# A convolution and a recurrent scan on one core: t is stored into the output as well, and the scan adds y to it there by accumulating transfers

## The chip, the core and the metric

The kernel runs on one core of one Trainium2 chip. The core has five engines with instruction streams of their own: TensorE (PE, with its weight loads shown as PEld), VectorE (DVE), ScalarE (ACT), GpSimd (POOL) and SyncE (SP, which here only issues transfers). Sixteen DMA engines move data between the large memory (HBM, called dram in the code) and the on-chip memory. Engines wait for each other on semaphores. The metric is the device time of one execution in microseconds.

## The reference

A layer of two blocks on x of 16 images, 128 channels, 64 x 64 places. The first block normalises over channels, quantises, applies a cubic, convolves 3 x 3 with three sets of weights, rounds each and adds them up; the second runs a recurrence over the 4096 places of each image.

```
# layer 0; _ln_c: norm over the 128 channels, _ln_t: the same on tokens
x = x + conv(_ln_c(x), g_pos, g_neg, bias, ...)     # 3 sets of weights, 3x3, each rounded and clipped
t = tokens(x)                                       # [16, 4096, 128]
t = t + ffn(_ln_t(t), W, V, gamma, beta)
return from_tokens(t)

def conv(...):
    v  = round(clip(x * input_factor, -1, 1) * 127) / 127 * 0.6
    fv = v + 0.1 * v**3                              # on 3x3 patches
    outs = [einsum(fv, (g_pos - g_neg)[i]) for i in range(3)]
    mem  = adc(outs[2]) + 4 * adc(outs[0]) + 2 * adc(outs[1]) + adc(outs[2])
    return mem * output_factor + bias                # adc: scale, round to 1/256, clip to +-16

def ffn(x, W, V, gamma, beta):
    Wx = x @ W.T
    Wx = (Wx - mean) * rsqrt(var + 1e-5) * gamma + beta     # mean, var over all 16*4096 tokens
    yt = 0
    for t in range(4096):
        yt = sigmoid(Wx[t] + yt @ V.T); ys[t] = yt
    return ys
```

The mean and variance over all tokens must be known before the first y, so the recurrence cannot begin before the convolution has ended.

## The kernel before

**First stage (phase1).** The work is cut into 32 units of two slabs (h = 0, 1) of 1024 places. The convolution is of the Winograd kind: six components, each a product with three taps, in float16 halves (H high, L low; Uh and Ul for the weights), nine matmuls for each component and set (line 2514). POOL, DVE and ACT make the components; DVE and ACT put the results together, and t is ready when POOL adds x to the scaled sum (line 542). Each half slab of t is then transposed (line 2486), multiplied by the centred W (line 2495), scaled, transposed back (line 2502), copied to wx_buf (line 834) and entered in the statistics (line 1670). SP stores t and wx to two scratch tensors in dram (line 297). The order of every engine's work is written out by hand as a list of calls on units: a few units, a loop of 5 x 4 units, and the rest of the units.

**Before the first matmul of the convolution** the weights are prepared: the largest absolute weight is found on each partition by DVE and across partitions by POOL's partition_all_reduce (line 456).

**Between the stages** the mean and variance are made of all 128 entries (line 2444), and scale and shift of them. Phase 2 is a block of its own, which begins when every engine and every store of the first has ended. SP has by then loaded four windows of wx without their last image (line 325), and loads that image first (line 3168).

**Second stage (phase2).** The recurrence is cut into K = 32 chunks of 128 places which run side by side; every chunk starts from the state that a short warm-up of 16 steps leaves at the end of the chunk before it. A step handles 16 images x 32 chunks = 512 columns in four groups: PE multiplies the last y by V (line 3371), DVE adds the scaled wx (line 3299), ACT takes the sigmoid (line 3271). Eight steps are a window of 2 MB; 16 windows in 4 rounds of 4 slots are the sweep. SP loads each window of wx (line 3177) and of t (line 3181), POOL adds y to t in two halves (line 3254), and SP stores the sum to the output (line 3194); a slot of t is loaded again only when its store has landed. At the end the state is compared with the start that was taken (lines 3342 to 3348, with another partition_all_reduce at line 3259); where it differs, all is swept again.

Of the kernel before, what the change touches and what calls it, by code (L numbers as in the profile page):

```python
# [24 lines left out]
PREFETCH = [("wx", RING - 1, RING - WARM + n, "kept", n) for n in range(WARM)] + \  # L25
           [("wx", 0, 0, "wx", 0), ("wx", 0, 1, "wx", 1)]


class Affine:


    def __init__(self, nc, stack):
# [5 lines left out]
        self.vt, self.mean_var, self.dev = sb("vt", CH), sb("mean_var", 2), sb("dev", 1)  # L38
        self.scale, self.shift, self.eps, self.unused = sb("scale", 1), sb("shift", 1), sb("eps", 1), sb("unused", 1)
# [4 lines left out]
class Windows:  # L44
# [3 lines left out]
    def __init__(self, nc, stack, t_dram, wx_dram):  # L48
# [5 lines left out]
                 for n in range(ARENA_SLOTS)]  # L54
        self.chip = {"kept": slots[0:WARM], "wx": slots[WARM:RING], "t": slots[RING:2 * RING]}
        self.arrived = {name: [stack.enter_context(nc.semaphore(f"{name}_in{n}")) for n in range(count)]
                        for name, count in (("kept", WARM), ("wx", RING), ("t", RING))}


def metaformer(nc, x, x_tok, g_pos, g_neg, bias, input_factor, output_factor, w_ffn_t, v_t, gamma, beta,  # L60
# [3 lines left out]
    with stay:  # L64
# [6 lines left out]
               bn_sums, gamma_col, beta_col, windows, affine)  # L71
        phase2(nc, out, windows, affine)


def phase1(nc, x, x_tok, g_pos, g_neg, bias, input_factor, output_factor, w_ffn_t, v_t, gamma, beta,
           bn_sums, gamma_col, beta_col, windows, affine):
# [17 lines left out]
    FIRST = 4  # L94

    ctx = ExitStack()
    with ctx:
# [15 lines left out]
        def parts(flat):  # L113
# [30 lines left out]
        H1 = sb("H1", [CH, 2, COMPS, QUADS, KP], f16)  # L144
        L1 = sb("L1", [CH, 2, COMPS, QUADS, KP], f16)
        H, L = [H0, H1], [L0, L1]
        Uh = sb("Uh", [CH, COMPS, SETS, TAPS, CH], f16)
        Ul = sb("Ul", [CH, COMPS, SETS, TAPS, CH], f16)
# [22 lines left out]
        gall = sb("gall", [CH, TAPS])  # L171
# [8 lines left out]


        names = """x_loaded0 x_loaded1 x_tok_loaded0 x_tok_loaded1 consts_loaded factors_loaded g_loaded
            t_stored0 t_stored1 wx_stored0 wx_stored1
            ident_zero ident_set cen_set zeroed gall_ready setup_ready ident16_set kf_ready
# [7 lines left out]
            diff_ready t3_ready pq_ready o2_ready d4_ready m12_ready m34_ready m05_ready lo12 lo34 lo05 t_ready""".split()  # L192
# [17 lines left out]

        block = ctx.enter_context(nc.Block())
# [32 lines left out]
        def loop(eng, step):  # L244
            with eng.Fori(0, LOOPS) as i:
                for n in range(LOOP0, LOOP0 + 4):
                    step(Unit(n, i))

# [33 lines left out]
        def _(sp):  # L282
# [3 lines left out]
            def load_x_tok(u, h):  # L286
                sp.dma_start(x_tok_buf[:, h, :], x_tok[2 * u.n + h]).then_inc(s[f"x_tok_loaded{h}"], 16)
# [11 lines left out]
            def store_t(u, h):  # L299
                sp.wait_ge(s["t_ready"], u.count(2, h + 1))  # L300
                store(u, h, "t", t_buf, "t_stored")
                if u.n < UNITS - 1:
                    load_x(u.at(1), h)

            def store_wx(u, h):
                sp.wait_ge(s["wx_copied"], u.count(4, 2 * h + 2))
                store(u, h, "wx", wx_buf, "wx_stored")
                if u.is_(UNITS - 2) and h == 1:
                    prefetch(0)
                    prefetch(1)  # L310
                if u.is_(UNITS - 1) and h == 0:
                    prefetch(2)
                    prefetch(3)

            def prefetch(n):
                if n == 0:
# [20 lines left out]
            sp.dma_start(g_all, g_pos.rearrange("c y n -> c (y n)")).then_inc(s["g_loaded"], 16)  # L337
            sp.dma_start(g_neg_all, g_neg.rearrange("c y n -> c (y n)")).then_inc(s["g_loaded"], 16)
            sp.dma_start(w_sb[:, :], w_ffn_t).then_inc(s["consts_loaded"], 16)
# [5 lines left out]
            next_x_tok(Unit(0), 0)  # L345
            next_x_tok(Unit(0), 1)
            next_x_tok(Unit(1), 0)
            next_x_tok(Unit(1), 1)
            first_x(0)
            first_x(1)  # L350
            next_x_tok(Unit(2), 0)
            next_x_tok(Unit(2), 1)
            next_x_tok(Unit(3), 0)
            store_t(Unit(0), 0)
# [3076 lines left out]
```

## Time and profile before

| | |
|---|---|
| time, median of 3 runs | 1768.06 us (1766.72 to 1769.69) |
| the profiled execution, own time | 1771.95 us |
| its span, first to last instruction | 1770.2 us |
| PE busy in the span | 1620.0 us (92%) |
| DVE, ACT, POOL busy | 1383.3, 1268.7, 1272.4 us |
| moved by DMA | 240.68 MB |
| first matmul of the convolution | 79.27 us |
| first DVE operation of the recurrence | 1530.62 us |

The busy shares are averages over stages with different limits. The forty slices of the page show three: up to about 80 us PE has nothing to do; then PE is busy throughout with DMA at about 0.3; from about 1500 us DMA is at 0.8 to 1.0 and PE has gaps. A line of the windows view gives, for one stretch, the busy time and the count of each engine, the clock granted to TensorE as a share of full speed, the mean busy share of the 16 DMA engines and what they moved.

### The profile page before, as it was taken

To read this page: it belongs to the slowest core of one execution; us is meant where nothing else is said; L and a number is where in the kernel's file an instruction comes from. 1 tells how busy PE (TensorE), PEld (TensorE's weight loads), DVE (VectorE), ACT (ScalarE), POOL (GpSimd) and SP (SyncE) were. 2 spreads that over 40 slices of the span, in tenths; PEclk is the share of its full clock that TensorE was granted. 3 is DMA by queue.
4 is the path that set the end of the run, shared out by engine and by line. 5 is a ranking of instruction groups with operands and counts; after the bars stand their busy time and mean duration, and the time that the engine had idled before them with its cause. 6 is when DMAs were issued, how large, how long until landed. Compare 5 with 4: busy or idle time off the path is not lost. (4 is left out here: it accounts for less than half of the span.)

```text
span 1770.2 us, 31964 instructions
## 1 busy us (share of the span) xinstructions
PE 1620.0 (92%) x8898; PEld 958.4 (54%) x8898; DVE 1383.3 (78%) x4036; ACT 1268.7 (72%) x2850; POOL 1272.4 (72%) x902
## 2 busy tenths in 40 slices
PE   0299989999999999999999999999999998699974
PEld 0044545555555555555555555555555555588764
DVE  7799987787878787878787878887977656688864
ACT  4477877777777777777777777767775555599874
POOL 4756988787888787878787878886969311058657
PEclk9999999999999999999999999999999999699987
DMA  3022332322333233222323223222222223989998
GB/s 143 12 74 70 108 108 96 96 98 95 99 101 100 95 98 96 96 97 96 96 96 98 96 96 96 96 84 96 96 72 72 72 92 114 364 335 419 429 411 332
DMA packets 94981, 240.68 MB, mean 136 GB/s; under 512 B 5712, under 2 KB 72016, under 8 KB 88400
## 3 DMA queue, kind: packets, MB, share of 16 engines
q1 hardware_dynamic: 94800, 238.57, 37.7%
q8 instruction: 76, 1.25, 0.3%
q14 instruction: 105, 0.86, 0.2%
HBM read 137.89 MB, written 100.66 MB: 135 GB/s over the span
## 5 line engine op out<-in xcount | busy, mean ns | idle before, releaser
L2514 PE MATMUL bank<-arena,Uh 128*128 128x512 f16 x1728 | 546.0, 384 | 36.3 <-POOL arena L536 30.1
L2514 PE MATMUL bank<-H,Uh 128*128 128x512 f16 x864 | 332.3, 385 | 2.0 <-DVE bank L1593 1.1
L2514 PE MATMUL bank<-H,Ul 128*128 128x512 f16 x864 | 332.1, 384 | 0.0
L2514 PE MATMUL bank<-arena,Ul 128*128 128x512 f16 x864 | 332.1, 384 | 0.0
L2514 PE MATMUL bank<-L,Uh 128*128 128x512 f16 x864 | 332.1, 384 | 0.0
L2514 PEld LDWEIGHTS bank<-arena,Uh 128*128 128x128 f16 x1728 | 169.4, 98 | 234.1 <-issue 35.0
L722 ACT ACTIVATE arena<-arena,nm_x,rk_x 128x128 int16<-128x128 f32 x512 | 203.9, 485 | 47.0 <-DVE nm_x L1544 40.0
L3371 PE MATMUL zp<-y_w,vt 128*128 128x128 f32 x1152 | 202.6, 327 | 29.6 <-ACT y_w L3271 17.2
L3254 POOL TENSOR_TENSOR arena<-arena,y_w 128x2048 f32<-128x2048 f32 x32 | 144.9, 4542 | 113.9 <-ACT y_w L3271 113.9
L542 POOL TENSOR_TENSOR arena<-arena 128x1024 f32<-128x1024 f32 x64 | 152.3, 2380 | 98.3 <-ACT arena L812 98.3
L3271 ACT ACTIVATE y_w<-z,shift 128x128 f32<-128x128 f32 x576 | 192.7, 396 | 33.5 <-DVE z L3299 16.0
L3371 PEld LDWEIGHTS zp<-y_w,vt 128*128 128x128 f32 x1152 | 177.4, 201 | 55.0 <-ACT y_w L3271 30.3
L1650 DVE BATCH_NORM_STATS2 st_t<-bank 128x6 f32<-128x128 f32 x512 | 113.5, 284 | 117.7 <-PE bank L2486 115.6
L536 POOL TENSOR_TENSOR L<-arena,H 128x448 f16<-128x448 f32 (+1 forms) x96 | 118.6, 1247 | 108.8 <-ACT H L763 108.6
L536 POOL TENSOR_TENSOR arena<-arena 128x448 f16<-128x448 f32 (+1 forms) x96 | 118.1, 1245 | 94.7 <-ACT arena L763 94.7
L825 ACT ACTIVATE arena<-bank,rs_t 128x128 f32<-128x128 f32 x512 | 145.3, 370 | 36.1 <-issue 26.2
L3299 DVE SCALAR_TENSOR_TENSOR z<-arena,scale,zp 128x128 f32<-128x128 f32 x384 | 121.0, 347 | 29.6 <-PE zp L3371 11.2
L2495 PE MATMUL bank<-wct,arena 128*128 128x128 f32 x1024 | 139.1, 280 | 4.9 <-ACT arena L825 4.9
L2514 PEld LDWEIGHTS bank<-L,Uh 128*128 128x128 f16 x864 | 84.7, 98 | 106.4 <-issue 1.1
L2495 PEld LDWEIGHTS bank<-wct,arena 128*128 128x128 f32 x1024 | 132.5, 196 | 16.9 <-issue 6.5
L498 POOL TENSOR_TENSOR arena<-arena 128x896 f32<-128x896 f32 (+1 forms) x56 | 133.5, 2384 | 5.1 <-DVE arena L1560 5.1
L2514 PEld LDWEIGHTS bank<-H,Uh 128*128 128x128 f16 x864 | 84.8, 98 | 90.7 <-DVE bank L1593 1.9
(118 smaller groups left out, 3251.1 us busy)
## 6 DMA issues: line engine op xcount, KB each, us to landing
arena<-in_x_tok SPq DMA_DIRECT2D x64, 512.0 KB, 3.4
arena<-in_x SPq DMA_DIRECT2D x64, 512.0 KB, 5.1
t_scratch<-arena SPq DMA_DIRECT2D x64, 512.0 KB, 3.8
wx_scratch<-arena SPq DMA_DIRECT2D x64, 512.0 KB, 3.1
arena<-t_scratch SPq DMA_DIRECT2D x16, 2048.0 KB, 14.9
out<-arena SPq DMA_DIRECT2D x16, 2048.0 KB, 17.9
wx_w<-wx_scratch SPq DMA_DIRECT2D x6, 2048.0 KB, 18.3
arena<-wx_scratch SPq DMA_DIRECT2D x6, 2048.0 KB, 14.9
```

Of the source, the lines that this page charges most:

```text
L498: nc.gpsimd.tensor_tensor(D[:, 0:n * 4 * K], wide[:, first + 2 * K:first + 2 * K + n * 4 * K], wide[:, first:first + n * 4 * K], ALU.subtr ...
L536: nc.gpsimd.tensor_tensor(L[u.image][there], F[here], H[u.image][there], ALU.subtract)\
L542: nc.gpsimd.tensor_tensor(t_buf[:, h, :], t_buf[:, h, :], x_buf[:, h, :], ALU.add)\
L722: last = nc.scalar.activation(q[:, tile_cols(k)], x_tok_buf[:, h, tile_cols(k)], ACT.Identity, bias=nm_x[:, h, k:k + 1], scale=rk_x[:, h, ...
L825: last = nc.scalar.activation(wn[:, t, k, :], wt_bank[:, tile_cols(k)], ACT.Copy, scale=rs_t[:, 2 * h + t, k:k + 1])
L1650: last = nc.vector.bn_stats(st_t[:, 2 * h + t, k, :], tw_bank[:, tile_cols(k)])
L2495: last = nc.tensor.matmul(wt_bank[:, tile_cols(k)], t_cols(h, t, k), wct[:, :], start=True, stop=True)
L2514: ins = nc.tensor.matmul(by_k(bank[u.pair(k)][:, :]), weights[:, c, g, tap, :], data, start=first and n == 0, stop=n == 3 * TAPS - 1, skip ...
L3254: last = nc.gpsimd.tensor_tensor(tt, tt, yy, ALU.add)
L3271: nc.scalar.activation(y_w[:, slot, g * GI:(g + 1) * GI, jj, :], z[:, g, jj % 2, :, :], ACT.Sigmoid, bias=shift[:, 0:1]).then_inc(y_ready[ ...
L3299: nc.vector.scalar_tensor_tensor(out=z[:, g, jj % 2, :, :], in0=wx[:, g * GI:(g + 1) * GI, jj, :], scalar=scale[:, 0:1], in1=cols(zp[g][jj ...
L3371: nc.tensor.matmul(cols(zp[g][jj % 2]), vt[:, :], prev_y(slot, jj, g), start=True, stop=True)\
```

## The change

t_buf is stored twice, to the scratch tensor and to the output. In the recurrence t is not loaded any more: when a window of y is complete, POOL issues one transfer that adds it to the output. There are four buffers for y, four for wx in the loop and four kept for the last round; they take the place of the t buffers and of the convolution's planes and weights. POOL's tensor_tensor on t is gone.

The two blocks are one. PE, DVE and ACT go from the last unit into the recurrence without a common stop; the drain has a new order, the last unit's t is made in one DVE operation (`finish`), and the statistics of all but the last two units are gathered ahead (`aggregate_most`). The warm-up has 12 steps. The shifted start states are taken by PE itself in two matmuls (`chunk_start`). Both partition_all_reduce are replaced by a matmul with the identity and a DVE reduction. The lists that order each engine's work are written out anew. The core of the diff, with the lists left out:

```diff
-PREFETCH = [("wx", RING - 1, RING - WARM + n, "kept", n) for n in range(WARM)] + \
-           [("wx", 0, 0, "wx", 0), ("wx", 0, 1, "wx", 1)]
+KEPT = RING
+PREFETCH = [("wx", RING - 1, n, "kept", n) for n in (2, 3, 0, 1)] + [("wx", 0, n, "wx", n) for n in range(RING)]
+BESIDE_FROM = KEPT
...
-        self.chip = {"kept": slots[0:WARM], "wx": slots[WARM:RING], "t": slots[RING:2 * RING]}
+        self.chip = {"kept": slots[0:KEPT], "wx": beside, "y": [slots[n] for n in (5, 6, 4, 7)]}
...
             def store_t(u, h):
                 sp.wait_ge(s["t_ready"], u.count(2, h + 1))
                 store(u, h, "t", t_buf, "t_stored")
+                slab = 2 * u.n + h
+                dst = out.rearrange("(s j) c (b n) -> s j c b n", s=SLABS_PER_IMAGE, b=IMAGES)[slab % SLABS_PER_IMAGE]
+                sp.dma_start(dst[:, :, slab // SLABS_PER_IMAGE].rearrange("j c n -> c j n"),
+                             t_buf[:, h, :].rearrange("c (j n) -> c j n", j=RING)).then_inc(s[f"t_out{h}"], 16)
...
+                if n == BESIDE_FROM:
+                    for name in ("M2_done", "M4_done", "m0_done", "m5_done"):
+                        sp.wait_ge(s[name], SETS * UNITS)
...
-            def largest_of_all():
-                pool.wait_ge(s["gmax_ready"], TAPS)
-                nc.gpsimd.partition_all_reduce(gall[:, :], gmax[:, :], CH, bass.bass_isa.ReduceOp.max)\
-                    .then_inc(s["gall_ready"], 1)
...
+            def largest_to_row():
+
+                pe.wait_ge(s["gall_ready"], 1)
+                nc.tensor.matmul(wt_bank[0:1, CH:2 * CH], gall[:, 0:1], ident[:, :], start=True, stop=True)\
+                    .then_inc(s["g_row_done"], 1)
...
+            def finish(u, h):
...
+                nc.vector.scalar_tensor_tensor(out=t_buf[:, h, :], in0=y_slab(0, h), scalar=so_col[:, 0:1],
+                                               in1=x_buf[:, h, :], op0=ALU.mult, op1=ALU.add).then_inc(s["t_ready"], 1)
...
+            def aggregate_most():
+
+                dve.wait_ge(s["bn_ready"], MOST)
+                nc.vector.bn_aggr(mean_most[:, :], bn_sums[:, 0:MOST, :].rearrange("p n s -> p (n s)"))\
+                    .then_inc(s["most_ready"], 1)
...
             def sweep(v):
                 with sp.Fori(0, ROUNDS - 2) as r:
-                    round_and_loads(v, r, RING)
-                round_and_loads(v, ROUNDS - 2, KEPT_FROM)
+                    for u in range(RING):
+                        for g in range(GROUPS):
+                            sp.wait_ge(z_ready[g], steps_before(v, r, u) + WIN)
+                        load_wx(r + 1, u)
...
-                        tt, yy = t_w[u][:, :, steps, :], y_w[:, u % 2, :, steps, :]
-                        last = nc.gpsimd.tensor_tensor(tt, tt, yy, ALU.add)
-                    last.then_inc(added, 1)
...
+            def sweep(v):
+                for w in range(ROUNDS * RING):
+                    for g in range(GROUPS):
+                        pool.wait_ge(y_ready[g], steps_before(v, 0, w) + WIN)
...
+                    pool.dma_start(out[w], y_w[w % RING].rearrange("c b j k -> c (b j k)"), accum_op=ALU.add,
+                                   max_dma_last_dim=8192).then_inc(summed[w % RING], 16)
...
                 for u in range(RING):
-
-                    act.wait_ge(added, windows_before(v, r, u) - 1 + ADDED_CREDIT)
-                    window(u % 2, steps_before(v, r, u))
+                    if not (isinstance(r, int) and r == 0):
+                        act.wait_ge(summed[u], (v * ROUNDS + r) * 16)
...
+                    window(u, steps_before(v, r, u))
...
+                        if chunk_start and jj == 0:
+
+                            zz, yy = cols(zp[g][0]), prev_y(slot, 0, g)
+                            nc.tensor.matmul(zz[:, :, 0], vt[:, :], zero_col[:, :], start=True, stop=True)
+                            nc.tensor.matmul(zz[:, :, 1:K], vt[:, :], yy[:, :, 0:K - 1], start=True, stop=True)\
+                                .then_inc(vy_ready[g], 1)
```

POOL in the recurrence, before; y_w is y, arena holds the windows of t.

```order
L542 TENSOR_TENSOR arena<-arena 128x1024 x6
L97 UNCONDITIONAL_BRANCH
L3241 UNCONDITIONAL_BRANCH
L3153 UNCONDITIONAL_BRANCH
L3153 ISA
L3251 ISA
L3254 TENSOR_TENSOR arena<-arena,y_w 128x16x128
```

The same place now; here the windows of y lie in arena.

```order
L582 TENSOR_TENSOR arena<-arena 128x1024 [waits x_loaded1,scaled]
L589 TENSOR_SCALAR arena<-arena,bias_col 128x1024 [waits consts_loaded,x_loaded0]
L589 TENSOR_SCALAR arena<-arena,bias_col 128x1024 [waits consts_loaded,x_loaded1]
L3334 COPY ends<-arena 128x512 [waits y_ready2,y_ready3,y_ready1,y_ready0]
L3328 DMA out<-arena 128x2x2048 [waits y_ready1,y_ready2,y_ready0,y_ready3,t_out1,t_out0]
L3328 DMA out<-arena 128x2x2048 [waits y_ready2,y_ready3,y_ready1,y_ready0] x15
```

POOL's additions have become 16 transfers, each waiting for a whole window of y, the first also for every store of t to the output.

SP at the end of the first stage, before; L325 are the early loads of wx windows, L3168 their last image, L3181 loads of t.

```order
L297 DMA wx_scratch<-arena 128x4x256 x2
L297 DMA t_scratch<-arena 128x4x256
L297 DMA wx_scratch<-arena 128x4x256
L325 DMA arena<-wx_scratch 128x3840 x2
L297 DMA t_scratch<-arena 128x4x256
L297 DMA wx_scratch<-arena 128x4x256
L325 DMA arena<-wx_scratch 128x3840 x2
L297 DMA wx_scratch<-arena 128x4x256
L97 UNCONDITIONAL_BRANCH
L3165 UNCONDITIONAL_BRANCH
L3168 DMA arena<-wx_scratch 128x256 x4
L3181 DMA arena<-t_scratch 128x4096 x2
```

The same place now; L358 are the early loads, L328 and L335 the stores of t to scratch and output, L3273 and L3278 the last image of the kept and of the other windows.

```order
L358 DMA arena<-wx_scratch 128x3840 x4
L328 DMA t_scratch<-arena 128x4x256
L335 DMA out<-arena 128x4x256
L315 DMA arena<-in_x 128x1024
L328 DMA wx_scratch<-arena 128x4x256 x2
L358 DMA side<-wx_scratch 128x3840 x4
L328 DMA t_scratch<-arena 128x4x256
L335 DMA out<-arena 128x4x256
L328 DMA wx_scratch<-arena 128x4x256 x2
L3272 DMA arena<-arena 128x256 x4
L3278 DMA side<-wx_scratch 128x256 x4
```

Eight windows are loaded early instead of four; the second four stand after unit 30's stores and ahead of all of unit 31's.

POOL before the first matmul, before; L456 is the partition_all_reduce, L465 to L485 make components, L536 the low halves.

```order
L536 TENSOR_TENSOR arena<-arena 128x2x7x32 x2
L465 TENSOR_TENSOR arena<-arena 128x1152
L456 ISA
L456 ISA gall<-gmax 128x3
L475 ISA
L475 TENSOR_TENSOR arena<-arena 128x288
L476 TENSOR_TENSOR arena<-arena 128x288
```

The same place now.

```order
L576 TENSOR_TENSOR arena<-arena 128x2x7x32
L505 TENSOR_TENSOR arena<-arena 128x1152
L576 TENSOR_TENSOR arena<-arena 128x2x7x32
L515 TENSOR_TENSOR arena<-arena 128x288
L516 TENSOR_TENSOR arena<-arena 128x288
```

The reduction across partitions is not on POOL any more, and one more low half stands there in its place.

## Rows read from the trace of the kernel before

**Rows 1.** Page, part 2: the span in 40 slices, for PE and DMA.

```profile
PE   0299989999999999999999999999999998699974
DMA  3022332322333233222323223222222223989998
GB/s 143 12 74 70 108 108 96 96 98 95 99 101 100 95 98 96 96 97 96 96 96 98 96 96 96 96 84 96 96 72 72 72 92 114 364 335 419 429 411 332
```

**Rows 2.** Windows by stage: length, busy (count), clock, DMA share, GB/s.

```profile
0.00:79.27 79.27, 4.63 (x35) 3.63 (x36) 60.35 (x138) 33.86 (x67) 47.11 (x46) 1.00 0.24 86
79.27:1490.30 1411.03, 1393.88 (x7622) 761.37 (x7623) 1119.69 (x3255) 1025.88 (x2166) 1075.31 (x822) 1.00 0.28 92
1498.00:1528.30 30.30, 14.25 (x62) 11.88 (x61) 13.39 (x47) 9.79 (x28) 1.93 (x1) 0.56 0.94 346
1530.60:1752.50 221.90, 201.15 (x1147) 175.91 (x1146) 182.36 (x579) 192.74 (x576) 138.70 (x31) 0.92 0.97 398
1531.00:1535.00 4.00, 3.64 (x18) 3.22 (x18) 3.02 (x10) 3.46 (x10) 0.00 (x0) 0.64 0.99 336
1535.00:1550.00 15.00, 15.00 (x89) 12.95 (x89) 13.97 (x44) 14.76 (x45) 0.00 (x0) 1.00 1.02 434
1752.50:1770.20 17.70, 0.00 (x0) 0.00 (x0) 2.58 (x3) 0.00 (x0) 6.57 (x3) 0.59 0.58 245
```

**Rows 3.** Page, part 6, and DMA view of 1498 to 1531 us.

```profile
arena<-t_scratch SPq DMA_DIRECT2D x16, 2048.0 KB, 14.9
out<-arena SPq DMA_DIRECT2D x16, 2048.0 KB, 17.9
...
arena<-wx_scratch SPq DMA_DIRECT2D x4, 1920.0 KB, 11.1
...
arena<-wx_scratch SPq DMA_DIRECT2D x4, 128.0 KB, 2.3
```

**Rows 4.** SP's waits, 1500 to 1771 us: total, times, longest.

```profile
SPq L3181 <- DMA out<-arena: 113.4, 10, 19.0
...
SPq L432 <- DMA wx_scratch<-arena: 7.3, 1, 7.3
```

**Rows 5.** Waits, 0 to 79.3 us: total, times, longest.

```profile
PE bank L2514 <- POOL arena L536: 29.0, 1, 29.0
...
POOL arena L475 <- issue: 7.3, 1, 7.3
...
POOL gall L456 <- ACT arena L741: 6.0, 1, 6.0
```

**Rows 6.** Timeline of PE at the convolution's end: start, length, what.

```profile
1489.50 0.39 PE L2514 MATMUL bank<-L,Uh 128*128 128x512 f16 x1
1489.73 0.60 PE L2502 MATMUL bank<-ident,arena 128*128 128x128 f32 x4
1490.17 1.06 PE L2495 MATMUL bank<-wct,arena 128*128 128x128 f32 x8
1491.16 0.66 PE L2486 MATMUL bank<-ident,arena 128*128 128x128 f32 x4
```

**Rows 7.** Timeline of DVE between the stages.

```profile
1520.80 3.62 DVE L2444 BATCH_NORM_AGGREGATE mean_var<-bn_sums 128x2 f32<-128x768 f32 x1
...
1530.62 1.12 DVE L3299 SCALAR_TENSOR_TENSOR z<-arena,scale,zp 128x128 f32<-128x128 f32 x4 [1.66 <-DMA arena<-wx_scratch]
...
1553.75 0.43 DVE L3317 COPY ends<-y_w 128x512 f32<-128x512 f32 x1 [0.66 <-ACT y_w L3271]
...
1555.81 1.54 DVE L3299 SCALAR_TENSOR_TENSOR z<-arena,scale,zp 128x128 f32<-128x128 f32 x4 [1.15 <-PE zp L3371]
```

**Rows 8.** Timeline of DVE and POOL at the end.

```profile
1752.59 1.74 DVE L3342 TENSOR_TENSOR drift<-y_w,ends 128x512 f32<-128x512 f32 x1 [0.57 <-ACT y_w L3271]
...
1764.62 0.38 POOL L3259 PARTITION_ALL_REDUCE worst_all<-worst  x1 [5.93 <-issue]
1765.03 0.15 DVE L3348 TENSOR_SCALAR again<-worst_all 128x1 int32<-128x1 f32 x1 [9.98 <-POOL worst_all L3259]
```

More of the change, by code:

```diff
@@ L209, in comp_weights @@
             return u[:, c].rearrange("p i t o -> p (i t o)")
+        scan = Scan(nc, ctx, out, windows, affine, banks, ident, wx_buf, [s["t_out0"], s["t_out1"]],
+                    [s[f"{n}_stored{h}"] for n in ("t", "wx") for h in range(2)])
         block = ctx.enter_context(nc.Block())
@@ L2562, in m5, with hold_clock @@
                 component(u, k, 5, bank_b, False).then_inc(s["m5_done"], 1)
+            def hold_clock(n):
+                pe.wait_ge(s["y0_rounded"], SETS * UNITS - 1)
+                for _ in range(n):
+                    nc.tensor.matmul(bank_a[Unit(UNITS - 1).pair(1)][:, 0:CH], ident[:, :], ident[:, :], start=True, stop=True)
             transpose_q(Unit(0), 0)
@@ new lines, in _, with __init__ @@
+            scan.tensor(pe)
+class Scan:
+    def __init__(self, nc, stack, out, windows, affine, banks, ident, wx_buf, t_in_out, stored_early):
+        f32, i32 = mybir.dt.float32, mybir.dt.int32
+        ALU, ACT, AX = mybir.AluOpType, mybir.ActivationFunctionType, mybir.AxisListType
+        TOLERANCE = 2.0 ** -18
+        WARM_STEPS = 12
+        STEPS = SIDE * SIDE // K
+        ROUNDS = STEPS // (WIN * RING)
+        GROUPS = 4
+        GI = IMAGES // GROUPS
+        kept, wx_w, y_w = windows.chip["kept"], windows.chip["wx"], windows.chip["y"]
+        wx_in, kept_in = windows.arrived["wx"], windows.arrived["kept"]
@@ L3226, in again_sweep @@
             def again_sweep(v):
                 for u in range(RING):
-                    sp.wait_ge(stored[u], v * (ROUNDS * 16))
+                    sp.wait_ge(summed[u], v * (ROUNDS * 16))
+                for s in range(SLABS_PER_IMAGE):
+                    sp.dma_start(out[s * RING:(s + 1) * RING].rearrange("j c n -> (j c) n"),
+                                 windows.dram["t"][s].rearrange("j c b n -> (j c) (b n)")).then_inc(restored[s], 16)
+                for n in restored:
+                    sp.wait_ge(n, v * 16)
@@ new lines, in scalar, with window @@
+        def scalar(act):
+            act.wait_ge(affine.affine_ready, 1)
+            def window(slot, n0, first=0):
+                for jj in range(first, WIN):
+                    for g in range(GROUPS):
+                        act.wait_ge(z_ready[g], n0 + jj + 1)
+                        nc.scalar.activation(y_w[slot][:, g * GI:(g + 1) * GI, jj, :], z[:, g, jj % 2, :, :],
+                                             ACT.Sigmoid, bias=shift[:, 0:1]).then_inc(y_ready[g], 1)
+            for n, first, n0 in WARM_UP:
+                window(n, n0, first)
+            for n in stored_early:
+                act.wait_ge(n, 16 * UNITS)
@@ L3290, in _, with begin, vector, window @@
+            sweep(0)
+            if_again(act, sweep)
+        def begin(dve):
+            slot, first, _ = WARM_UP[0]
+            nc.vector.memset(zero_col[:, :], 0.0).then_inc(start_ready, 1)
+            nc.vector.memset(y_w[slot][:, :, first - 1, :], 0.0).then_inc(start_ready, 1)
+        def vector(dve):
             dve.wait_ge(affine.affine_ready, 1)
-            def window(wx, n0):
-                for jj in range(WIN):
+            def window(wx, n0, first=0):
+                for jj in range(first, WIN):
```

2920 lines of the change are left out of this document (1458 added, 1462 removed).

## The prediction

> **What bounds the kernel now.** I read the slices of the page first, then the windows by stage, then the waits, and last the timelines at the three seams. The slices [rows 1] show three stages. Up to about 80 us PE is idle while the DMA engines are at most at 0.4. Then PE is full for 1400 us with DMA at about 0.3. The last six slices have DMA at 0.8 to 1.0 and gaps on PE. The windows give this sizes [rows 2]. From 79.27 to 1490.30 us PE is busy for 1393.88 of 1411.03 us, so 17 us at most can be won there by any order of the work. Ahead of it PE does 4.63 us in 79.27; the first matmul of the convolution waits 29.0 us for POOL [rows 5]. In the recurrence, 1530.60 to 1752.50 us, the DMA share is 0.97, and SP waits 113.4 us in total for stores to the output before it can load t again [rows 4]. Where nothing disturbs it, ACT makes 45 sigmoids in 15 us (1535 to 1550) [rows 2]; a step has four, so a step takes 1.333 us. The 144 steps would take 192 us and take 222, so about 30 us are lost to transfers, to the restart of the chunks and to the slow clock at the beginning. Between the last convolution matmul (1489.50 + 0.39 us) [rows 6] and the first z (1530.62) [rows 7] lie 40.7 us.
>
> So the change must be priced in four places: the start, the convolution, the seam and the recurrence with its end.
>
> **The start.** POOL, on which the first matmul waits, stands idle for 6.0 us ahead of the partition_all_reduce and 7.3 us behind it [rows 5], 13.3 us together. Both go; PE and DVE do the reduction with a few short operations. What is late next is DVE: it is busy for 60.35 of the first 79.27 us [rows 2] and keeps nearly all of that work, so at most 18.9 us can go. Two more loads of x stand ahead of the second half of the weights, which costs POOL's first operation a microsecond or two. I take 10 us off, between 0 and 17.
>
> **The convolution.** The second store of t adds 64 transfers of 512 KB where the DMA share is 0.28; it is covered by PE, and the cover is thick: t_buf is used again a unit later. The lists are new on every engine, but the matmuls are the same, and PE's 17 us of idle time bound a gain; I take 0, between a gain of 8 and a loss of 15. Six groups of unit 30's small matmuls that ran behind the last convolution matmul now stand ahead of it. Two neighbours start 0.44 and 0.99 us after one another [rows 6]; four of the short and two of the long kind make 3.7 us. The last convolution matmul, E, thus ends at 1489.9 - 10 + 3.7 = 1483.6 us.
>
> **The seam.** What starts the first z is the last image of the kept windows, and it now stands at the end of a longer queue. From E on, SP issues four loads of 1920 KB (they wait for the last convolution matmul, since they overwrite its weights), four stores of t with 512 KB, two of wx with 512 KB and then the image of 128 KB: 10880 KB or 11.1 MB. Before, at this place, the engines moved 346 GB/s at a share of 0.94 (1498 to 1528) [rows 2], so 368 at a full share; 11.1 MB take 30.3 us. The landing of such an image took 2.3 us [rows 3]. I take S, the first z, at E + 32 = 1515.6 us. The bounds are 26 us (the 434 GB/s of the undisturbed scan [rows 2]) and the 40.7 us of before. The shorter final aggregation (3.62 us [rows 7]), the merged blocks and the 7.3 us wait for all stores [rows 4] are gains of the compute side, and they are covered by this queue. The steps are done about 15 us earlier than before, most of it from the start.
>
> **The recurrence.** There are 140 steps instead of 144: 186.7 us. The slow clock at the start costs about 2 us: in 1531 to 1535 the clock is 0.64 and only 10 sigmoids are done [rows 2]. The restart of the chunks (1553.75 to 1555.81 [rows 7]), which drained PE and left it at the slow clock, is replaced by a second small matmul. Without any wait on transfers the last y is thus ready at S + 189.
>
> Transfers: at 434 GB/s 2 MB take 4.8 us. In the loop 8 windows of wx are loaded, 38.4 us, and 16 windows of y are added to the output. What such an addition costs no row shows. From below it is a plain store of the same bytes, 4.8 us. From above it is three such transfers one after the other (the output read, y read, the sum written), 14.5 us. The nearest rows are the pair that it replaces, one load of t and one store of the same window [rows 3]: the same bytes are read and written, 9.7 us. I take that. The transfers then need 16 x 9.7 + 38.4 = 193.6 us. They cannot begin before the first window of y is complete, 12 + 8 steps after S: 26.7 us, with the 2 us of the slow clock and some 1.3 us for the issue 30 us. From there to the end they have always something to do: in the first two rounds a window needs 14.5 us of transfer and 10.7 us of steps, so ACT runs ahead until, with four buffers of y, it waits for their additions. ACT's wait for `summed` is the new wait; behind it stand all sigmoids, and PE and DVE wait for those. The last addition lands at S + 30 + 193.6 = 1739.2 us. The end then takes about as long as it took from the last comparison to the end of the span, 1765.03 to 1770.2 or 5 us [rows 8]; POOL's last addition and the 5.93 us ahead of the second partition_all_reduce [rows 8] are gone but would be covered anyway.
>
> **The sum.** Span 1744.2 us against 1770.2. The profiled execution took 1771.95 us, 1.75 more than its span, so 1745.95 now, 26.0 us less. The median of the runs shown is 1768.06; 26.0 off it is 1742.1. Measurement tells a change from none at about 0.2%, 3.5 us.
>
> A rule of the Trainium skill stands beside the price. The page "Collectives: The Full Stack", section "The bandwidth ceiling: the fold count and why AG ≠ RS ≠ AR", says that a transfer that adds reads two sources through one read ring, so that it runs at half the rate of a copy; that is the factor of two taken here. Its figures (32.35 GB/s over two engines) would give an estimate of 8.1 us for 2 MB over 16 engines, and by that the sum would be 1717. No run shown so far has such a transfer.
>
> **Rivals.**
>
> *The additions are cheap and the steps bound the scan.* Below 8.1 us an addition, 30 + 16p + 38.4 + 5 falls under 189 + 1.3 + p + 5, and the steps set the end. At 4.8 us the last addition lands 6.1 us after the last y, and the span ends at S + 200, the time 54.8 us below before: 1713. For it speaks that a load and a store run through different ends of a DMA engine, so that the second read might hide behind the write. Against it, that in 15 undisturbed us of the scan before, loads and stores together made 434 GB/s [rows 2] at a share of 1.00, no more than one kind could hope for.
>
> *The additions are dear.* An addition must read the output, add and write back. If the three follow one another, 14.5 us each, the transfers need 270.4 us, 76.8 more than taken, and the time is 1819, slower than before. The place is the same wait of ACT for `summed`, from round 1 on. The point from which it decides is 9.7 + 29.5 / 16 = 11.5 us an addition: from there on the new kernel is slower. For it speaks that a plain store already takes 17.9 us to land in the crowded queue [rows 3] and that a read must return before each write; against it, that many rows of one transfer are in flight together, and that the DMA engines have stood at a share of 1.0 with mixed loads and stores without losing rate.
>
> *The change doesn't do what it says at the start and in the convolution.* If DVE holds the first matmul where it is, and the new lists cost PE 10 us of gaps, E and S come 20 us later: 1762. For it speaks DVE's load in the first stage; against it, that POOL's 13.3 us are idle time on the engine that PE waits for.
>
> **How the numbers follow.** I give the forecast 0.46, cheap additions 0.32, dear additions 0.16, the slow first stage 0.06. The forecast's own range is 1724 to 1765: 10 us either way from the start and the seam, and 16 us for each microsecond of price. Cheap additions reach down to 1713 with the start as taken, or 1708 with more won there. The range from 1710 to 1800 leaves out the lower end of these and most of the dear additions, somewhat under 2 in 10. Faster by over 0.2% needs a time under 1764.5: nearly all of the forecast (0.43), all cheap additions (0.32) and half of the slow first stage (0.03), 0.78. Slower means over 1771.6: the dear additions (0.16) and a little of the others (0.02), 0.18; the rest, 0.04, lies between.
>
> **What would show it.** In the profile after: the first convolution matmul near 69 us and no POOL gap there; E near 1484; DMA at 0.9 or more from E to S, with the last image of the kept windows ending the wait of the first z; from some 30 us after S a DMA share near 1.0 to the end; ACT waiting for transfers to the output from round 1 on, some tens of microseconds in all; 16 additions with 9 to 10 us of DMA time each. If ACT doesn't wait for them and steps follow each other every 1.33 us to the end, additions are cheap. If the wait of ACT exceeds 60 us they are dear. A first matmul later than 75 us would show the start wrong; PE gaps in the middle slices, the lists.

## The result, and the profile after

The changed kernel takes 1761.99 us (median of 8 runs, 1761.45 to 1763.62) against 1768.56 us for the kernel before on the same chip (1766.72 to 1769.69). The ratio is 0.9966, with a 95% interval of 0.9955 to 0.9976. It is faster, by 6.6 us; 26 were forecast. The profiled execution took 1763.22 us with a span of 1761.4, where the forecast had a span of 1744.2: 17.2 us are missing.

The slices of the page show the same three stages as [rows 1]. In the last four slices the DMA share is again 0.8 to 1.0, but with 183 to 288 GB/s where it was 332 to 429, as an addition is counted once:

```profile
PE   1389999999999999999999999999999999698894
...
DMA  4022343333333333333333333333332246669998
GB/s 155 1 67 101 120 155 121 121 120 119 123 120 120 111 126 122 123 111 126 121 124 112 126 119 124 108 132 119 108 108 96 96 160 230 267 193 288 271 215 183
```

The windows answer to [rows 2]. Their columns are the stretch and its length, the busy time of PE, PE's weight loads, DVE, ACT and POOL, then the granted clock, the DMA share and GB/s. The first three are the convolution, then come the pause behind the first z and a stretch in which only additions run:

```profile
74.00:260.00 186.00, 175.19 (x898) 87.55 (x899) 165.58 (x480) 136.72 (x284) 145.28 (x112) 0.98 0.31 103
260.00:1100.00 840.00, 833.72 (x4620) 463.57 (x4618) 692.13 (x2024) 622.66 (x1340) 726.63 (x534) 1.00 0.36 120
1100.00:1490.00 390.00, 384.15 (x2112) 213.53 (x2111) 299.02 (x771) 259.40 (x543) 252.34 (x189) 1.00 0.37 131
1526.30:1556.00 29.70, 28.78 (x168) 25.64 (x168) 26.41 (x83) 27.84 (x82) 0.61 (x1) 0.91 0.06 20
1662.00:1738.00 76.00, 74.45 (x438) 64.22 (x436) 67.61 (x221) 71.16 (x222) 8.01 (x7) 1.00 1.03 214
```

The kernel before, in the same stretches of its convolution:

```profile
79.30:260.00 180.70, 169.09 (x867) 84.21 (x868) 163.26 (x458) 141.23 (x291) 134.36 (x101) 0.98 0.25 82
260.00:1100.00 840.00, 836.90 (x4639) 462.81 (x4638) 661.86 (x2041) 625.74 (x1340) 691.39 (x537) 1.00 0.30 98
1100.00:1490.00 390.00, 387.57 (x2117) 214.02 (x2115) 294.55 (x758) 258.61 (x537) 249.53 (x186) 1.00 0.26 84
```

Length less PE's busy time is PE's idle time: 11.6, 3.1 and 2.4 us before, 10.8, 6.3 and 5.9 us after. So the convolution won 0.8 us at its beginning and lost 3.2 in the loop (260 to 1100) and 3.4 in the units behind it. PE's waits in those last units (1100 to 1490 us) are for ACT:

```profile
PE bank L2622 <- ACT arena L811: 3.9, 3, 2.2
PE bank L2603 <- ACT arena L869: 1.4, 1, 1.4
```

In the kernel before the longest of them was:

```profile
PE bank L2495 <- ACT arena L825: 1.7, 1, 1.7
```

At the start PE's last wait ahead of the first matmul of the convolution, where [rows 5] had POOL, is now for DVE:

```profile
PE bank L2622 <- DVE side L1560: 28.5, 1, 28.5
```

The first z of the recurrence, in DVE's timeline (start, length, engine, line, operation, tiles, and in brackets the idle time ahead with what ended it), answers to [rows 7]. Behind it stand the pauses of DVE at the start of the second round of the scan, two of four of that kind:

```profile
1526.33 1.12 DVE L3390 SCALAR_TENSOR_TENSOR z<-arena,scale,bank 128x128 f32<-128x128 f32 x4 [8.92 <-DMA arena<-arena]
...
1593.51 1.12 DVE L3390 SCALAR_TENSOR_TENSOR z<-side,scale,bank 128x128 f32<-128x128 f32 x4 [5.56 <-issue]
1595.26 0.69 DVE L3390 SCALAR_TENSOR_TENSOR z<-side,scale,bank 128x128 f32<-128x128 f32 x2 [0.64 <-PE bank L3448]
1599.07 1.12 DVE L3390 SCALAR_TENSOR_TENSOR z<-side,scale,bank 128x128 f32<-128x128 f32 x4 [3.12 <-issue]
```

DVE's waits from 1530 us to the end (engine, line, releaser: total, times, longest):

```profile
DVE z L3390 <- issue: 16.6, 4, 5.6
DVE z L3390 <- PE bank L3448: 3.7, 12, 0.6
```

ACT's waits in the same stretch are one row:

```profile
ACT arena L3348 <- DVE z L3390: 18.3, 9, 5.5
```

ACT does not wait for a single addition. It waits for DVE, and in its four long pauses DVE waits for nothing that the profile shows ("issue"). SP's last wait, where [rows 4] had the stores, is for the additions:

```profile
SPq L3296 <- DMA out<-arena: 117.9, 1, 117.9
```

The DMA issues of the page, beside [rows 3], give the time from issue to landing of an addition (KB each, median us):

```profile
out<-arena POOLq DMA_DIRECT2D x16, 2048.0 KB, 27.8
```

The marks of the run: first convolution matmul at 73.95 us, last one (E) ended at 1494.9, first z (S) 1526.33, first addition issued 1556.36, last addition issued 1738.20, DMA engines full until about 1754.8, end 1761.4. The end of the queue has a tail. Behind 1755 us the DMA share is 0.08 and less, about one engine of sixteen, and SP, which waits for the last addition, goes on at 1760.1:

```profile
1755.00:1758.00 3.00, 0.00 (x0) 0.00 (x0) 0.00 (x0) 0.00 (x0) 0.00 (x0) 0.50 0.08 16
```

### The profile page after: what moved, and what is told of

It reads as the page before. It is cut to its first block, busy times and chain, and to the rows that moved or that the text cites. A ratio compares the mean times of both kernels' runs of the same rounds, so it can differ in the third digit from the quotient of the medians.

```text
span 1761.4 us, 31652 instructions
## 1 busy us (share of the span) xinstructions
PE 1611.1 (91%) x8880; PEld 951.1 (54%) x8880; DVE 1414.9 (80%) x4025; ACT 1254.9 (71%) x2826; POOL 1197.2 (68%) x898
## 4 chain that ended last, share of the span: by engine, by line
PE 85%; issue 4%; DVE 4%; ACT 2%; SPq 1%; POOL 1%; DMA 1%; DVEq 0%; ACTq 0%; POOLq 0%
PE bank L2622 61%; PE bank L3448 10%; PE bank L2603 6%; PE bank L2610 3%; PE bank L2591 3%; PE bank L2572 1%; SPq L328 1%; ACT arena L765 1%; DVE st_x L1571 1%; DMA arena<-arena 0%; DVE arena L1681 0%; DVE nm_x L1590 0%; POOL arena L505 0%; DVE arena L1596 0%; POOL arena L576 0%
## 5 line engine op out<-in xcount | busy, mean ns | idle before, releaser
L2622 PE MATMUL bank<-arena,side 128*128 128x512 f16 x2592 | 600.8, 385 | 42.8 <-DVE side L1560 28.5
L2622 PE MATMUL bank<-side 128*128 128x512 f16 x2592 | 599.7, 384 | 4.4 <-ACT arena L832 3.2
L2622 PEld LDWEIGHTS bank<-arena,side 128*128 128x128 f16 x2592 | 252.1, 98 | 328.5 <-issue 41.1
L2622 PEld LDWEIGHTS bank<-side 128*128 128x128 f16 x2592 | 252.6, 98 | 285.8 <-ACT arena L832 3.6
L3448 PE MATMUL bank<-arena,vt 128*128 128x128 f32 x1112 | 194.1, 323 | 27.6 <-ACT arena L3348 25.1
L3348 ACT ACTIVATE arena<-z,shift 128x128 f32<-128x128 f32 x560 | 185.8, 395 | 33.7 <-DVE z L3390 27.3
L3448 PEld LDWEIGHTS bank<-arena,vt 128*128 128x128 f32 x1112 | 169.0, 196 | 52.7 <-ACT arena L3348 37.5
L576 POOL TENSOR_TENSOR side<-arena,side 128x448 f16<-128x448 f32 (+1 forms) x96 | 122.7, 1304 | 63.2 <-ACT side L806 63.1
L3390 DVE SCALAR_TENSOR_TENSOR z<-side,scale,bank 128x128 f32<-128x128 f32 x384 | 121.2, 347 | 28.3 <-issue 16.6
L845 ACT ACTIVATE arena<-arena,cs_col 128x1024 int16<-128x1024 f32 x96 | 110.8, 1155 | 2.1 <-DVE arena L1666 2.0
```

The source lines that it names most:

```text
L576: nc.gpsimd.tensor_tensor(L[u.image][there], F[here], H[u.image][there], ALU.subtract)\
L2622: ins = nc.tensor.matmul(by_k(bank[u.pair(k)][:, :]), weights[:, c, g, tap, :], data, start=first and n == 0, stop=n == 3 * TAPS - 1, skip ...
L3348: nc.scalar.activation(y_w[slot][:, g * GI:(g + 1) * GI, jj, :], z[:, g, jj % 2, :, :], ACT.Sigmoid, bias=shift[:, 0:1]).then_inc(y_ready[ ...
L3390: nc.vector.scalar_tensor_tensor(out=z[:, g, jj % 2, :, :], in0=wx[:, g * GI:(g + 1) * GI, jj, :], scalar=scale[:, 0:1], in1=cols(zp[g][jj ...
L3448: nc.tensor.matmul(cols(zp[g][jj % 2]), vt[:, :], prev_y(slot, jj, g), start=True, stop=True)\
```

## The experiments

All edits are to the changed kernel unless another is named. Times are medians. Each run was timed beside the kernel before, which gave 1767.9 to 1769.8 us in these sets; each ratio is against it. The sets ran on different chips, so differences of about 2 us between a run and one of another set, the changed kernel's 1761.99 us among them, tell nothing.

**Plain stores in place of additions.**

```
- pool.dma_start(out[w], y_w[...], accum_op=ALU.add, max_dma_last_dim=8192)
+ pool.dma_start(out[w], y_w[...], max_dma_last_dim=8192)
```

> The 16 windows of y are stored plainly to the output instead of being added to it, so t is missing from what is stored. Theory (an addition costs twice a copy, 9.8 us for 2 MB, and sets the last 200 us): a store costs 4.9 us, the transfers need 16 x 4.9 + 38.4 = 117 us and no longer bind; ACT does not wait for a buffer of y; the last y is ready some 10 us earlier (the stalls at the starts of rounds 1 and 2 go) and the span ends 8 to 12 us behind it. Time 1762 less 20 to 30: 1732 to 1742. Rival (the steps of the scan, or POOL that issues the transfers, set the end and not the addition): the store lands as late as the addition, time within 4 us of 1762.

Measured: 1747.64 us (ratio 0.9875, 0.9854 to 0.9895), faster, but less than the theory has it. The stretch without loads:

```profile
1662.00:1738.00 76.00, 72.84 (x428) 62.61 (x427) 68.28 (x217) 70.74 (x216) 5.02 (x7) 1.00 0.46 190
```

Seven stores fill 0.46 of 76 us, 5.0 us each; an addition takes 9.8 (2 MB at the 214 GB/s above). So an addition costs about twice a plain store. The last store leaves 10.1 us before the end of the span; the last addition left 23.2. But the steps did not get faster, which the theory expected. DVE's pauses stayed although nothing had to be waited for:

```profile
DVE z L3389 <- issue: 15.5, 4, 5.4
```

The pauses stand where DVE jumps back to the head of its loop (after steps 44 and 76). ACT and PE jump after 76 and 108, and at 108 there is no pause. That led to the next run.

**The same, with DVE's loop of the scan written out.**

```
- with dve.Fori(0, ROUNDS - 1) as r:
-     ...
+ for r in range(ROUNDS - 1):      # the first sweep only
+     ...
```

> The kernel with plain stores (t is missing from what is stored), and DVE's loop over the first three rounds of the scan written out, so that DVE doesn't jump. With plain stores the last y came 211 us behind the first z, as with additions, and DVE stood still for 4.9 and 2.5 us at the start of round 1 and as long at round 2, where nothing in the profile explains it. Theory (DVE's jump back to the head of its loop costs this, some 8.5 us each time): both gaps go, the last y comes at S + 194 to 196, time 1747.6 less 15 to 17: 1730 to 1733. Rival (the gaps come from the transfers that run at that time, or from ACT's and PE's loops): they stay, and the time is within 3 us of 1747.6.

Measured: 1731.83 us (ratio 0.9794, 0.9774 to 0.9813), 15.8 us less than with the loop. DVE's waits in the scan:

```profile
DVE z L3389 <- PE bank L3453: 5.0, 25, 0.3
DVE z L3420 <- ACT arena L3347: 0.7, 1, 0.7
```

The pauses are gone, and the last window's store is issued 194.6 us behind the first z (1524.93 to 1719.49), 17 us sooner than with the loop. So DVE's two jumps cost 17 us of the scan. The Trainium skill (page "Runtime: NRT & Kernel Launch", section "Instruction fetch mechanics") states that a taken branch whose target is not in the small window of loaded instructions forces a transfer before the engine goes on. These runs agree with it: about 8.5 us a jump, while the DMA engines stood at a share of about 1.0. They show that the pauses go with the jump; that the pause is the fetch itself they do not show.

**Two loads later.**

```
  prefetch(4)
  prefetch(5)
- prefetch(6)
- prefetch(7)
  store_t(Unit(31), 0)
  ...
  scan.last_kept(sp)
+ prefetch(6)
+ prefetch(7)
```

> Two of the four loads of 1920 KB that stand ahead of the last unit's stores are issued behind the last image of the kept windows. Theory (the DMA queue holds the first z, 8.9 us behind the compute side, and the DMA engines idle for 20 us afterwards): the first z at 1517 to 1519 instead of 1526.3, all later transfers as much earlier, time 1762 less 7 to 9: 1753 to 1755. Rival (the two loads now run into the first windows, which then wait for them, or the transfers of the scan lose as much): first z earlier, but the end within 3 us of 1762.

Measured: 1753.38 us (ratio 0.9905, 0.9889 to 0.9922). The theory holds: 8.6 us less than the changed kernel, 16.5 less than the kernel before beside it. The first z now follows DVE's own chain without a wait for a transfer:

```profile
1517.76 0.16 DVE L2542 TENSOR_TENSOR shift<-beta_col,shift 128x1 f32<-128x1 f32 x1
1517.95 1.12 DVE L3390 SCALAR_TENSOR_TENSOR z<-arena,scale,bank 128x128 f32<-128x128 f32 x4
```

E was 1495.4, so the seam takes 22.5 us instead of 31.4, and the first addition is issued at 1547.86 instead of 1556.36. The two loads fill the pause behind S, in which the DMA engines had stood at 0.06.

**The same, with DVE's loop written out** (the edits of the last two runs together).

> The kernel with two loads issued later (1753.4 us), and DVE's loop of the scan written out. Theory (the additions bind: the DMA engines have work without a gap from the first addition to the end): the steps are done sooner, ACT waits instead for its buffers of y, some 15 us in all, and the last addition lands where it did; time 1752 to 1754.5. Rival (the 17 us of gaps in the steps set the end, and the full queue only looks as if it did): time 1737 to 1745.

Measured: 1752.39 us (ratio 0.9910, 0.9894 to 0.9927). The pauses are gone, and the 1.0 us less is no more than the sets differ by: the theory holds. ACT's waits in the scan show why:

```profile
ACT arena L3348 <- DMA out<-arena: 12.8, 4, 3.5
ACT arena L3348 <- DVE z L3390: 1.4, 5, 0.4
```

Here is the wait that the prediction had named: ACT stands for its buffers of y. The additions are the queue that sets the end, and DVE's jumps had only hidden it. In the changed kernel they do so by little: between the last issue (1738.2) and the end of the full queue (1754.8) lie 16.6 us, of which the last addition takes 9.8, so the queue was some 7 us behind the steps (an estimate).

**The first window added in two halves** (on top of the last one).

```
+ if w == 0:
+     for half in range(2):   # four steps each
+         pool.dma_start(out[w][..., rows, :], y_w[0][:, :, rows, :], accum_op=ALU.add, ...)
```

> The kernel of the run before (two loads later, DVE's loop written out), and the first window of y is added in two halves of four steps each, so that the first addition is issued some 5.4 us earlier, while the DMA engines are nearly idle. Theory (the additions are a queue that is full from the first of them to the end): everything behind it moves up by the 4.9 us that the half takes: 1747 to 1749. Rival (half-size pieces of 512 bytes cost what they win, or the end is set by the steps): within 2 us of the run before.

Measured: 1750.92 us (ratio 0.9898, 0.9881 to 0.9914). This is 1.5 us less than the run before: the four times lie below those of that run on the same chip (1748.8 to 1751.2 against 1751.6 to 1753.2), but far from the 4.9 us of the theory; the rival's "within 2 us" holds. The first addition was issued 24.5 us behind S (30.5 without the halves), but the span from S to the end fell by 1.7 us only (1516.99 to 1749.4, against 1516.24 to 1750.3). The trace shows where the rest went:

```profile
1541.50:1544.00 2.50, 2.50 (x16) 2.14 (x16) 2.37 (x8) 2.41 (x8) 2.12 (x1) 1.00 0.00 0
1544.00:1550.00 6.00, 6.00 (x38) 5.22 (x37) 5.57 (x18) 5.84 (x19) 1.99 (x1) 1.00 1.32 153
```

For 2.5 us behind the issue (1541.46) nothing moves, and then the first half, alone in the queue, moves at 153 GB/s, where whole additions run at 214. At that rate a half takes 6.9 us instead of 4.9 (an estimate). So the cost of the small pieces, which the rival named, took most of the gain.

**The reduction back on POOL** at the start.

```
- PE, DVE: largest_in_rows, largest_to_row, spread
+ nc.gpsimd.partition_all_reduce(gall, gmax, CH, ReduceOp.max)   # behind rows_apart(Unit(0), 1)
```

> The changed kernel with the reduction over the partitions back on POOL at the start (behind the same operation as before), and the two small matmuls on PE gone. All else as changed. Theory (POOL's 13.3 us around the reduction were half filled again, since DVE, running beside a busy POOL, needs longer for the same operations, so the reduction itself is worth about the 5.3 us that were measured): first convolution matmul 78 to 81, and DVE's sums of 1152 columns behind the reduction fall to 1.35 us, against 1.6 to 2.0 in the changed kernel; time 1766 to 1769. Rival (the reduction was worth 10 or more and the new lists cost 5): first matmul at 84 or later, time 1771 or more. Second rival (the lists alone gave the 5.3 us): first matmul at 74 to 76, time 1761 to 1764.

Measured: 1767.63 us (ratio 0.9994, 0.9983 to 1.0005), first convolution matmul at 79.75 us, 5.8 later. The theory's numbers hold. POOL's timeline with the reduction back:

```profile
41.47 0.50 POOL L501 PARTITION_ALL_REDUCE gall<-gmax  x1 [5.66 <-ACT arena L790]
48.60 0.99 POOL L581 TENSOR_TENSOR arena<-arena 128x448 f16<-128x448 f32 x1 [6.63 <-issue]
```

Two of DVE's sums in the same kernel, while POOL is idle:

```profile
41.85 1.34 DVE L1543 TENSOR_TENSOR arena<-arena 128x1152 f32<-128x1152 f32 x1
...
43.67 1.36 DVE L1545 TENSOR_TENSOR arena<-arena 128x1152 f32<-128x1152 f32 x1
```

POOL in the changed kernel at the same place:

```profile
36.30 1.19 POOL L576 TENSOR_TENSOR arena<-arena 128x448 f16<-128x448 f32 x1
41.28 0.79 POOL L515 TENSOR_TENSOR arena<-arena 128x288 f32<-128x288 f32 x1 [3.79 <-issue]
42.04 1.02 POOL L516 TENSOR_TENSOR arena<-arena 128x288 f32<-128x288 f32 x1
43.03 2.51 POOL L525 TENSOR_TENSOR arena<-arena 128x576 f32<-128x576 f32 x1
45.49 2.33 POOL L576 TENSOR_TENSOR arena<-arena 128x576 f16<-128x576 f32 x1
47.80 2.06 POOL L505 TENSOR_TENSOR arena<-arena 128x896 f32<-128x896 f32 x1
```

The same two sums of DVE in the changed kernel:

```profile
42.33 1.95 DVE L1543 TENSOR_TENSOR arena<-arena 128x1152 f32<-128x1152 f32 x1
...
44.75 1.99 DVE L1545 TENSOR_TENSOR arena<-arena 128x1152 f32<-128x1152 f32 x1
```

Without the reduction POOL's next operation starts 12.3 us earlier (36.30 against 48.60). Of these, 3.8 turn into a wait of POOL at 41.28. The profile names no releaser, but the kernel does: `pair_34` waits for `o2_ready`, which ACT's `doubles` (L784) gives, and that stands behind ACT's normalisation, which was late behind DVE:

```profile
36.73 3.18 ACT L765 ACTIVATE arena<-arena,nm_x,rk_x 128x128 int16<-128x128 f32 x8 [3.30 <-DVE arena L1596]
39.82 1.00 ACT L796 ACTIVATE arena<-bank 128x1024 f32<-128x1024 f16 x1
40.72 0.43 ACT L784 ACTIVATE arena<-arena 128x288 f32<-128x288 f32 x1
```

Another 2.5 go into the five operations behind it, which take 8.6 us (41.28 to 49.86) beside a working DVE and 6.1 (49.57 to 55.65 in the other kernel) beside an idle one. That leaves 6.0, about the 5.8 measured. DVE's sums suffer as well: 1.95 and 1.99 us instead of 1.34 and 1.36. The Trainium skill (page "SBUF — State Buffer", section "Who interferes with whom") states that a DVE instruction with two inputs in SBUF contends with a POOL instruction that reads SBUF. Both timelines agree with it in these operations.

**The weights ahead of the second unit's x.**

```
- load_x_tok(Unit(1), 0)
  sp.dma_start(g_neg_all, ...)
+ load_x_tok(Unit(1), 0)
  load_x_tok(Unit(1), 1)
```

> The two loads of the second unit's x that stand around the second half of the weights go behind it. Theory (the start is a chain that begins with POOL's first subtraction when the weights are there): POOL begins 1.5 to 3 us earlier than 17.8 and the first convolution matmul comes 1.5 to 3 us earlier than 73.95; time 1759 to 1761. Rival (DVE's work on the second unit sets the start): its statistics come later and the first matmul stays at 74 or comes later; time 1762 or more.

Measured: 1762.32 us (ratio 0.9956, 0.9939 to 0.9972), first matmul 74.27. The rival holds. POOL begins 1.4 us earlier (16.42 against 17.82) and waits as long for DVE at its next operation:

```profile
16.42 2.62 POOL L497 TENSOR_TENSOR arena<-arena 128x1152 f32<-128x1152 f32 x1 [12.74 <-DMA arena<-in_g_neg]
20.47 2.07 POOL L505 TENSOR_TENSOR arena<-arena 128x896 f32<-128x896 f32 x1 [1.43 <-DVE arena L1606]
```

**t stored once.**

```
  store(u, h, "t", t_buf, "t_stored")
- sp.dma_start(out..., t_buf[:, h, :]...).then_inc(s[f"t_out{h}"], 16)
```

> The second store of t, to the output, is left out with the waits for it; t is missing from the output. All other lists are those of the changed kernel. What lost 6.6 us in the convolution? If it is the traffic of these 64 transfers (and PE's own program, fetched at the loop's ends, is late behind it), the last convolution matmul comes 5 to 8 us earlier, near 1488, and PE's waits that nothing in the profile explains fall from 5.9 to about 3 us as before. If it is the new lists of ACT, DVE and POOL, it stays within 2 us of 1494.9 with the same gaps. Behind it the seam has two transfers of 512 KB less, 2 to 3 us. Time 1752 to 1755 by the first, 1758 to 1762 by the second.

Measured: 1760.78 us (ratio 0.9951, 0.9935 to 0.9968), E at 1491.5 and 1418.6 us behind the first matmul, against 1421.0 (1419.6 to 1421.7 in the other runs whose convolution is unchanged). The time lies in the second theory's range, E between the two. PE's waits in the loop (260 to 1100 us) of the kernel before:

```profile
PE bank L2514 <- issue: 3.1, 4, 0.9
```

Of the changed kernel:

```profile
PE bank L2622 <- issue: 5.8, 4, 2.3
PE bank L2610 <- DVE st_t L1707: 0.5, 2, 0.3
```

Of this run:

```profile
PE bank L2604 <- DVE st_t L1701: 2.7, 4, 1.0
PE bank L2616 <- issue: 1.8, 4, 0.7
```

Without the second store PE's pauses at the four jumps fall from 5.8 to 1.8 us, but DVE is late there for 2.7 instead of 0.5, so that 1.8 of 6.3 us are won in the loop.

**The loops of the convolution written out.** On top of the kernel with two loads later and DVE's scan loop written out, first on PE alone, then on PE, ACT, DVE and POOL.

```
- loop(pe, step)
+ for n in range(LOOP0, LOOP0 + 4 * LOOPS):
+     step(Unit(n))
```

> The kernel with two loads later and DVE's loop of the scan written out (1752.4 us), and PE's loop of the convolution (five passes of four units) written out too, so that PE doesn't jump. In the changed kernel PE stood 0.97, 2.34, 1.12 and 1.34 us at the four jumps, 5.8 us together (0.92, 0.82, 0.56 and 0.80, 3.1 together, in the kernel before). Theory (PE's own jump costs this): these gaps go, the last convolution matmul comes 4 to 6 us earlier behind the first, 1415 to 1417 us instead of 1420 to 1421, time 1746.5 to 1748.5. Rival (the jumps of ACT, DVE and POOL in the same place hold PE as soon as its own is gone, as in the run with t stored once, where DVE took half of it): 1 to 2 us, time 1750 to 1752.

With PE alone it measured 1751.88 us (ratio 0.9912, 0.9895 to 0.9928). The rival holds: PE's own pauses are gone, and DVE is late once behind each of the four jumps:

```profile
PE bank L2610 <- DVE st_t L1707: 4.5, 4, 1.3
```

> The same with the loops of the convolution written out on PE, ACT, DVE and POOL. Theory (jumps cost the loss in the loop, whichever engine jumps): no gap of PE above 0.3 us between 260 and 1100 us, last convolution matmul 1414 to 1416 us behind the first, time 1746 to 1748; what is then left against the kernel before (1410.6, and 3.7 for the moved matmuls) is the lists behind the loop, 1 to 2 us. Rival (more instructions to fetch, by the DMA engines that the stores use, cost as much as the jumps): time 1751 to 1754.

With all four engines it measured 1744.91 us (ratio 0.9870, 0.9853 to 0.9886). The theory holds, with about 1 us more than it gave. The windows have PE busy without a gap through the whole loop:

```profile
260.00:1100.00 840.00, 840.00 (x4666) 468.47 (x4664) 709.09 (x2039) 626.03 (x1353) 729.68 (x538) 1.00 0.35 120
```

E comes 1413.8 us behind the first matmul (74.57 to 1488.4), 7.1 less than in the changed kernel. This version is the fastest of those that add y to the stored t: 7.0 us below PE's loop alone on the same chip, 17.1 below the changed kernel and 23.0 below the kernel before (1767.92 beside it).

## Why the prediction was wrong

That the additions, in one queue that is full from the first of them, set the end was right, if only by some 7 us. The path by which they were to do it, ACT held by its buffers of y, did not appear. Four terms of the sum were mis-sized, and together with the seam (0.6 us better than forecast) they give 4.7 + 6.6 - 0.6 + 10.1 - 3.7 = 17.1 of the missing 17.2 us.

- **"I take 10 us off, between 0 and 17"** (the start): 5.3 came off. The prediction named DVE as the next to be late, and it is: the first matmul waits for the low half of the weights from DVE. What failed is "13.3 us together; both go". Of the 12.3 us by which POOL goes on sooner, 3.8 came back as a wait for ACT, which was late behind DVE, and 2.5 because POOL's operations take longer beside a working DVE. The range for this term held.
- **"The lists are new on every engine ... I take 0"** (the convolution): 6.6 us were lost, inside the bounds given. PE's idle time grew by 3.2 us in the loop and by 3.4 in the units behind it, less 0.8 at the beginning; the remaining 0.8 is not placed. The first part lies at the jumps: with all loops written out it goes, and with it the 3.1 us that the kernel before lost there. The second part is waits for ACT; whether the order of ACT's list causes them was not tried, so its cause stays open. "The cover is thick" failed in part: without the second store of t the idle time in the loop was 1.8 us shorter, all of it at the jumps.
- **"The transfers then need 193.6 us"**: from the first issue to SP's release behind the last addition it was 203.7 (1556.4 to 1760.1). The price of an addition, 9.7 us, was right (9.8). The engines were full for 198.4 us (to 1754.8); less 16 times 9.8 that leaves 41.6 us for 8 loads, 5.2 each beside additions, not 4.8. Behind it come 5.3 us of tail, which the sum did not have. Why the last engine was late was not tried.
- **"5 us" at the end**: 1.3 behind the last addition. This error of 3.7 us hides part of the one before; that they cancel is luck.
- The seam: 31.4 us against 32, and the last image of the kept windows ended the wait, as said. That this queue was 8.9 us longer than the chain on the compute side was not priced; moving two loads wins it.
- "The last y is thus ready at S + 189" failed by 22 us: it was S + 211. DVE's two jumps, 17 us, were missing; the rest is the step: without jumps the windows followed each other every 10.97 us, not 10.67. This cost nothing in the sum, since the additions end later still. But the jumps are the reason why ACT's wait for `summed`, forecast at some tens of us, did not appear at all: 0 us in the changed kernel, 12.8 with two loads later and DVE's loop written out.

Of the rivals, cheap additions are refuted by their price. With plain stores and without jumps the span ends at S + 204.7, near the S + 200 that the rival named, so the rival's sum was fair. Dear additions are refuted by the price too. "The change doesn't do what it says at the start and in the convolution" gave 1762 and 1762 was measured, but not by its own steps: E came 11.3 us later than forecast, not 20, and transfers and end gave the rest, so the agreement is luck. It asked both stages to miss whole; a miss of half in each lay well within the bounds that the prediction itself had written down.

The rule of the Trainium skill named in the prediction (page "Collectives: The Full Stack", section "The bandwidth ceiling: the fold count and why AG ≠ RS ≠ AR") had an addition at half the rate of a copy. The trace agrees with the factor, 9.8 against 5.0 us, and not with the estimate of 8.1 us from its figures.

## What to carry to other kernels

Look for the loops of every engine in the trace and read what stands at the jumps. A pause ended by "issue", repeated once a pass, was the price of the jump here; write the loop out to test it. Taking it off one engine won nothing clear (PE alone) while the next engine's jump stood right behind it. When one resource is full from some point to the end, look at what delays its start: two loads moved into the pause ahead of it won more than all of the change. Idle time of one engine doesn't all come off the total: price what comes into the gap at the durations beside a busy neighbour, and ask which other engine is late next. Where the profile names no releaser, the kernel's own waits do.

## What the runs showed of the hardware

- Adding 2 MB from SBUF to the output takes 9.8 us at a DMA share of 1.03, 214 GB/s counted once, where a store takes 5.0. In pieces of 512 bytes it ran at 153 GB/s.
- A jump of DVE at the head of a loop of 128 operations cost about 8.5 us beside a full DMA queue, in two pauses (5.56 and 3.12 us) with six operations between them. In the convolution, at a share of 0.36, PE's four jumps cost 0.97 to 2.34 us each. How much of the difference comes from the fuller queue and how much from the engine and its loop was not separated.
- The same two sums of 1152 columns took DVE 1.34 and 1.36 us beside an idle POOL, 1.95 and 1.99 beside a busy one.
